# The merge of a two-layer scan network on eight cores: which gathers run ahead of the last barrier, and how large each is

## The chip, the cores and the metric

One Trainium2 chip, eight cores in two dies of four (cores 0 to 3 and 4 to 7). The metric is device time in microseconds (us) of the slowest core, from launch to the end. All eight cores run the same program: image = core // 4 of the batch of two, and each core runs one whole image through both layers and then writes one quarter of that image's output. There is no exchange between cores.

Five engines work beside each other: TensorE (PE, matrix products), VectorE (DVE), ScalarE (ACT), GpSimd (POOL) and SyncE (SP). DMAs are issued from the queues of SP and POOL; the indirect gathers, which pick rows of a DRAM tensor by a table of row numbers, are issued from POOL.

## The reference, cut to what matters

Layer 0 (a convolution and a selective scan) is computed before the part that the change touches. Layer 1 and its merge:

```python
# x: (2, 96, 96, 96), L = 96*96 = 9216 positions
s1 = x.transpose(0, 2, 3, 1).reshape(B, L, C)      # rows
s2 = x.transpose(0, 3, 2, 1).reshape(B, L, C)      # columns
s3, s4 = s1[:, ::-1], s2[:, ::-1]
def s6(x):
    u, (Bm, Cm), delta = lin(x, xw, xb), split(lin(x, bcw, bcb)), lin(x, dw, db)
    a = exp(-softplus(delta))                      # = sigmoid(-delta)
    h = scan(h = a * h + (1 - a) * Bm * u)          # 256 states, along L
    return lin(Cm * h, yw, yb)
y_cat = concat([s6(s1), s6(s2), s6(s3), s6(s4)], -1)   # 1024 wide
out = lin(lin(y_cat, mw, mb) * sigmoid(lin(y_cat, gw, gb)), ow, ob)
x = x + out
```

## The kernel before

The 256 states of the scan are two halves of 128 partitions (`ct` 0 and 1), and there are four directions (`NDIR`). The last part of the kernel has two stages with a barrier of all engines between them (`barrier(..., 3)`; each engine adds one to a semaphore and waits until all five have).

**Scan stage.** DVE runs 96 scans of 768 positions (`scan`, line 1457): first those of state half 0, mixed with some of half 1, then the remaining 36 of half 1 alone. Each result goes from a ring of six buffers to DRAM (`h_d[ct]`) by a store that SP issues as soon as the scan is done (line 767); a scan waits until the store of six scans earlier has landed. After scan number `first_half` (the end of half 0) SP also loads the merge weights, 2 MB (line 766).

While DVE runs the last 36 scans, POOL gathers what the merge needs of half 0. A core's quarter is cut into `PIECES` = 6 pieces of `TM` = 384 positions; `HALF_PIECES` = 3. `gather_x1(0)` issues four gathers of x1 (96 rows of three pieces each) and `gather_states(0, 0)` four of the states of half 0 (128 rows of three pieces each). Ahead of each is a `pace()` wait: one gather for every three scans. All eight are ahead of the barrier.

At the end of the scan stage ACT and DVE make x1's first piece (`high_x(0)`, `low_x(0)`: a value is split in a high and a low part, so that fp32r products keep fp32's exactness) and split the merge weights (lines 1208 and 1496). Then comes the barrier.

**Merge stage.** Behind the barrier POOL issues `gather_second(m)` for m = 0, 1, 2, that is four gathers of one piece each of state half 1 (12 in all, 128 rows of 1536 bytes each), with no waits between them; then twelve gathers of three pieces each for the second half of the quarter (`gather_x1(1)`, `gather_states(0, 1)`, `gather_states(1, 1)`), each paced by the number of mix products that PE has done (`merge_psum`).

For each piece m the engines do, in this order on their own queues:

- ACT: `high_x(m)` (line 1202), then `high_part(m)`, eight casts of y (line 1217), then the two gates of piece m-1 (line 1228).
- DVE: `low_x(m)` (line 1491), then `times_c(m)`, eight products of C and h (line 1513) with eight low parts (line 1504), then the closing of piece m-2 and the two products of piece m-1 (lines 1524 and 1537).
- PE: `mix(m, j)` for j = 0 to 3, each 24 matmuls (line 1912), and between them the products `project_c(m + 1, ...)` of the next piece in three portions of 9, 9 and 6 matmuls (line 1896).

PE's order is fixed in the code:

```python
project_c(0, 0, 2 * NDIR)
for m in range(PIECES):
    for j in range(4):
        mix(m, j)
        if m + 1 < PIECES:
            project_c(m + 1, *c_after[j])      # waits for low_x(m + 1): x1_split
        if m and j == 0:
            project(m - 1)
```

So the first portion of `project_c(1, ...)` stands between `mix(0, 0)` and `mix(0, 1)`. `high_x(m)` waits for x1's gathers (`merge_x1_in`, one count for pieces 0 to 2, one for 3 to 5); `times_c(m)` waits for the gathers of the states (`merge_in`).

Of the kernel before, what the change touches and what calls it, by code (L numbers as in the profile page):

```python
# [92 lines left out]
NDIR = 4  # L93
# [7 lines left out]
PIECES = 6  # L101
TM = LQ // PIECES
HALF_PIECES = PIECES // 2
# [11 lines left out]
def vmamba_then_s6(nc, x, win, wdw, wdv, v192, wxp, alog, dp, wdel, wout, w1, b1, yw, yb, wt, bm, ow, ob, const, inner,  # L115
                   pick, out):
    ctx = ExitStack()
    with ctx:
# [3 lines left out]
        def sem(name):  # L122
            return ctx.enter_context(nc.semaphore(name))
# [6 lines left out]
        h_d = [nc.dram_tensor(f"h{ct}_d", [NDIR, 128, L], F32).ap() for ct in range(NPASS)]  # L130
        x1_d = nc.dram_tensor("x1_d", [2, C, L], F32).ap()
# [132 lines left out]
        at_y, HALF_LOAD = at_first + 2 * WEIGHTS, HALF_PIECES * PIECE  # L264
        x_late, y0_late, *y1 = lay(0, [HALF_LOAD] * 4)
        _, m_w, y0_early, x_early = lay(at_first, [WEIGHTS, WEIGHTS, HALF_LOAD, HALF_LOAD])
        at_c = at_y + 2 * HALF_LOAD
        _, _, _, m_g, m_p = lay(at_tail, [PIECE, 2 * PIECE, 2 * PIECE, 2 * TM, 2 * TM])
        at_x_hi, at_y_hi, at_x_lo = at_tail, at_tail + PIECE, at_tail + 5 * PIECE + 4 * TM
        assert at_c + 2 * LAT <= 4 * L and at_x_lo + PIECE <= ARENA  # L270
        m_w = m_w.rearrange("p (k m) -> p k m", k=8)
        w_hi, w_lo = (part_at(f"w_{i}", at_first + i * WEIGHTS, [128, 8, 2 * LAT]) for i in range(2))
        y_half = [[v.rearrange("p (k t) -> p k t", k=NDIR) for v in y] for y in ((y0_early, y0_late), y1)]
# [4 lines left out]
        x_half = [v[0:C].rearrange("p (k t) -> p k t", k=NDIR) for v in (x_early, x_late)]  # L278
# [4 lines left out]
        def by_ways(v):  # L283
            return v.rearrange("p (e o) t -> p e o t", o=2)

        def x_piece(m):

            m, v, last = m % HALF_PIECES, x_half[m // HALF_PIECES], 2 * HALF_PIECES - 1
            return v.rearrange("p (e o) (u t) -> p e (o u) t", o=2, t=TM)[:, :, m:last - m + 1:last - 2 * m, :]
# [4 lines left out]
        def y_piece(of, ct, m, k):  # L294
            return of[ct][m // HALF_PIECES][:, k, m % HALF_PIECES * TM:(m % HALF_PIECES + 1) * TM]
# [134 lines left out]
        merge_in = [[sem(f"merge_in_{ct}_{p}") for p in range((2, 4)[ct])] for ct in range(NPASS)]  # L430
        merge_x1_in = [sem(f"merge_x1_in_{p}") for p in range(2)]
# [4 lines left out]
        merge_psum = sem("merge_psum")  # L436
# [6 lines left out]
        def leave(eng):  # L443
            eng.drain().then_inc(phase_done, 1)

        def enter(eng, index):
            eng.wait_ge(phase_done, ENGINES * (index + 1))

        def barrier(eng, index):

            leave(eng)
            enter(eng, index)

        def wait(eng, semaphore, count):

            if count > 0:
                eng.wait_ge(semaphore, count)
# [323 lines left out]
        def _(pool):  # L781
# [72 lines left out]
            def gather(to, of, pieces, column, arrived):  # L854
                rows = of.rearrange("o c (q t) -> (o c q) t", t=pieces * TM)
                numbers = (picked if pieces == 1 else picked_thirds)[0:to.shape[0], column:column + 1]
                pool.indirect_dma_start(to, None, rows, bass.IndirectOffsetOnAxis(ap=numbers, axis=0)).then_inc(arrived, 16)

            def gather_states(ct, s):
                for k in range(NDIR):  # L860
                    pace()
                    gather(y_half[ct][s][:, k, :], h_d[ct], HALF_PIECES, s * HALF_PIECES * NDIR + k, merge_in[ct][-1 if s else 0])

            def gather_second(m):
                for k in range(NDIR):
                    gather(y_piece(y_half, 1, m, k), h_d[1], 1, m * NDIR + k, merge_in[1][m])

            def gather_x1(s):
                for d in range(NDIR):
                    lowest = (s + 1) * HALF_PIECES - 1 if d % 2 else s * HALF_PIECES  # L870
                    pace()
                    gather(x_half[s][:, d, :], x1_d, HALF_PIECES, (PIECES + lowest) * NDIR + d, merge_x1_in[s])
# [13 lines left out]
            steps = iter(range(2 * NDIR))  # L886

            def pace():
                pool.wait_ge(l1_scanned, first_half + 3 * next(steps))

            gather_x1(0)
            gather_states(0, 0)
            barrier(pool, 3)
            steps = iter(range(3 * NDIR))

            def pace():
                wait(pool, merge_psum, next(steps) * 2 // 3)

            for m in range(HALF_PIECES):
                gather_second(m)  # L900
            gather_x1(1)
            gather_states(0, 1)
            gather_states(1, 1)
# [3 lines left out]
        def _(act):  # L907
# [289 lines left out]

            def high_x(m):

                act.wait_ge(merge_x1_in[m // HALF_PIECES], 16 * NDIR)  # L1200
                wait(act, merge_c_psum, 2 * NDIR * m)
                act.copy(by_ways(x_hi), x_piece(m)).then_inc(x1_high, 1)

            act.wait_ge(l1_scanned, len(scans))
            high_x(0)
            act.wait_ge(merge_weights_in, 16)
            for i in range(2 * NDIR):
# [25 lines left out]
        def _(dve):  # L1233
# [157 lines left out]
            def add_residual(u):  # L1391
                c, _, at = unit(u)
                m, psum = NCH - 1 - c, bank[6 + u % 2]
                ahead, behind = x_of(c, at), x_of(m, T - UT - at)
                dve.wait_ge(post_out, u + 1)
                for third in {c // 6, m // 6}:
                    dve.wait_ge(post_x_in[third], 16)
                dve.tensor_tensor(ahead, psum[0:C, 0:UT], ahead, ALU.add).then_inc(x1_ready, 1)
                dve.tensor_tensor(behind, psum[0:C, UT:T][:, ::-1], behind, ALU.add).then_inc(x1_ready, 1)
# [100 lines left out]
            def low_part(m, n):  # L1500

                ct, k = parts[n]
                dve.wait_ge(y_high, 2 * NDIR * m + n + 1)
                dve.tensor_tensor(y_piece(y_low, ct, m, k), y_piece(y_half, ct, m, k), y_hi[m % 2][:, n, :].bitcast(F32),
                                  ALU.subtract).then_inc(y_split, 1)

            def times_c(m):

                for n, (ct, k) in enumerate(parts):
                    y, use = y_piece(y_half, ct, m, k), 2 * NDIR * m + n  # L1510
                    dve.wait_ge(merge_in[ct][min(m, HALF_PIECES) if ct else m // HALF_PIECES], 16 * NDIR)
                    dve.wait_ge(merge_c_psum, use + 1)
                    dve.scalar_tensor_tensor(y, bank[5 + use % 3][:, 0:TM], b1s[:, 6 + ct:7 + ct], y,  # L1513
                                             ALU.add, ALU.mult).then_inc(merge_y, 1)
                    if n >= 2:
                        low_part(m, n - 2)
                low_part(m, 2 * NDIR - 2)
                low_part(m, 2 * NDIR - 1)
# [502 lines left out]
```

## Time and profile before

| what | us |
|---|---|
| median of 3 runs | 2773.04 |
| lowest and highest run | 2770.88, 2804.62 |
| the profiled execution, its own time | 2770.29 |
| its span on the slowest core (core 0) | 2768.4 |
| spans of the eight cores | 2760.8 to 2768.4 |

The span runs from the first to the last instruction of a core; the profiled execution took 1.9 us more than the longest of them. All times of rows below are us from the start of a core's span. Where nothing else is said, rows are of core 0. A row of a timeline gives start, duration, engine, line, operation, output<-inputs with shapes, and in brackets how long the engine idled before it and what released it. L857 is the line in the helper `gather`, so all gathers have that line; `picked_thirds` is the table for gathers of three pieces, `picked` that for one piece.

### The profile page before, as it was taken

The numbers are of one execution on the slowest core, as the hardware profiler recorded it, in microseconds if no ns is written. First come the engines' busy times: TensorE is split into PE (matmuls) and PEld (weight loads), VectorE is DVE, ScalarE is ACT, GpSimd is POOL, SyncE is SP. The second block draws the span as 40 slices with busy tenths as digits, with TensorE's granted clock in tenths as the row PEclk, the third lists the DMA queues.
The fourth block names the chain that finished last, engine by engine and source line by source line (L and its number), as shares of the span: only waits on it lengthen the run. The fifth ranks groups of instructions, "written<-read, shape, count | busy, mean of one in ns | idle before, by whom it ended". The sixth has DMA issues, their size and how long they took to land.

```text
span 2768.4 us, 43412 instructions; the slowest of 8 cores (2760.8 to 2768.4 us)
## 1 busy us (share of the span) xinstructions
PE 2274.4 (82%) x13662; PEld 1666.3 (60%) x13662; DVE 2579.2 (93%) x2455; ACT 2330.8 (84%) x3899; POOL 2288.0 (83%) x909
## 2 busy tenths in 40 slices
PE   4888888887888888888888888888888667887599
PEld 1746666666666666666666666666666556544398
DVE  5969999999999999999999999999999997798953
ACT  3349999999999999999999999999999888577632
POOL 2249999999999999999999999999999994442220
PEclk9989999999999999999999999999999999998599
DMA  3331111121111211112121121211111335345840
GB/s 94 119 114 43 58 51 53 45 65 58 44 54 51 66 39 62 54 45 75 47 74 52 56 69 47 65 51 62 61 44 62 84 100 177 99 170 201 263 121 11
DMA packets 71882, 215.09 MB, mean 78 GB/s; under 512 B 11548, under 2 KB 16550, under 8 KB 70855
## 3 DMA queue, kind: packets, MB, share of 16 engines
q1 hardware_dynamic: 67300, 198.86, 22.6%
q0 software_dynamic: 3392, 12.98, 1.5%
q8 instruction: 113, 1.85, 0.3%
q14 instruction: 113, 0.93, 0.1%
q10 hardware_dynamic: 964, 0.47, 0.1%
HBM read 136.35 MB, written 75.92 MB: 77 GB/s over the span
## 4 chain that ended last, share of the span: by engine, by line
ACT 28%; PE 19%; issue 18%; DVE 16%; POOL 15%; DMA 3%; ACTq 1%; DVEq 0%; POOLq 0%; SPq 0%
POOL arena L821 12%; ACT banks L1036 11%; ACT arena L1046 9%; DVE arena L1363 8%; PE banks L1738 6%; PE banks L1733 4%; PE banks L1912 4%; DVE arena L1287 3%; DVE arena L1457 2%; DVE arena L1351 2%; ACT arena L1022 1%; ACT arena L986 1%; ACT arena L1030 1%; POOL arena L800 1%; ACT arena L1026 1%
## 5 line engine op out<-in xcount | busy, mean ns | idle before, releaser
L1363 DVE TENSOR_TENSOR_SCAN arena<-banks,carry,arena 128x512 f32<-128x512 f32 x1728 | 2046.6, 1261 | 12.4 <-ACT banks L1036 9.3
L821 POOL TENSOR_TENSOR arena<-arena 128x1536 f32<-128x1536 f32 x576 | 1996.4, 3836 | 0.0
L1738 PE MATMUL banks<-cst,arena 128*128 128x128 f32 x10584 | 1350.2, 276 | 356.0 <-DVE arena L1363 170.7
L1738 PEld LDWEIGHTS banks<-cst,arena 128*128 128x128 f32 x10584 | 1169.2, 141 | 773.8 <-DVE arena L1363 572.6
L1036 ACT ACTIVATE banks<-arena,aneg 128x512 f32<-128x512 f32 x1728 | 1196.0, 692 | 110.7 <-DVE arena L1363 107.4
L1046 ACT ACTIVATE arena<-banks,cct 128x384 f32<-128x384 f32 x1152 | 649.9, 564 | 6.0 <-PE banks L1738 5.3
L1733 PE MATMUL banks<-arena,cst 128*128 128x512 f32 x612 | 314.4, 595 | 0.7 <-ACT arena L986 0.7
L800 POOL TENSOR_TENSOR arena<-arena 128x1024 f32<-128x1024 f32 x54 | 147.4, 2731 | 33.6 <-DVE arena L1325 33.6
L1457 DVE TENSOR_TENSOR_SCAN arena<-arena 128x768 f32<-128x768 f32 x66 | 117.5, 1806 | 3.6 <-DMA h_d<-arena 0.9
L1647 PE MATMUL banks<-arena,wdl 97*128 97x512 f32 x216 | 110.2, 594 | 0.6 <-ACT cct L982 0.3
L1875 PE MATMUL banks<-arena 96*128 96x384 f32 x288 | 108.2, 530 | 2.4 <-DVE arena L1437 2.4
L1861 PE MATMUL banks<-arena,cst 128*128 128x480 f32 (+1 forms) x192 | 75.7, 555 | 38.7 <-DVE arena L1457 38.7
L1912 PE MATMUL banks<-y_hi,w 128*128 128x384 f32 x384 | 103.5, 343 | 0.0
L1287 DVE SCALAR_TENSOR_TENSOR arena<-arena,taps 128x2304 f32<-128x2304 f32 x32 | 97.3, 3077 | 0.6
L1217 ACT CAST y_hi<-arena 128x384 fp32r<-128x384 f32 x48 | 24.5, 513 | 86.5 <-DVE arena L1513 81.5
L1733 PEld LDWEIGHTS banks<-arena,cst 128*128 128x128 f32 x612 | 92.6, 191 | 2.3 <-ACT arena L986 1.5
L807 POOL COPY carry<-arena 128x12 f32<-128x12 f32 x144 | 84.0, 584 | 8.0 <-DVE arena L1363 8.0
L1875 PEld LDWEIGHTS banks<-arena 96*128 96x128 f32 x288 | 59.4, 210 | 48.4 <-issue 10.0
L878 POOL TENSOR_TENSOR arena<-arena 128x384 f32<-128x384 f32 x24 | 33.3, 1395 | 65.6 <-ACT arena L1165 65.6
L1861 PEld LDWEIGHTS banks<-arena,cst 128*128 128x128 f32 x192 | 37.9, 258 | 75.8 <-issue 74.5
L1179 ACT COPY arena<-arena 128x1536 f32<-128x1536 f32 x24 | 68.2, 2841 | 15.5 <-DVE arena L1457 15.5
L792 POOL TENSOR_TENSOR x_rows_lo<-arena,x_rows_hi 97x588 fp32r<-97x588 f32 x12 | 29.7, 2488 | 57.9 <-ACT x_rows_hi L957 57.9
(169 smaller groups left out, 1868.9 us busy)
## 6 DMA issues: line engine op xcount, KB each, us to landing
arena<-bc_d SPq DMA_DIRECT2D x144, 512.0 KB, 3.7
h_d<-arena SPq DMA_DIRECT2D x96, 384.0 KB, 2.4
y_d<-arena SPq DMA_DIRECT2D x17, 768.0 KB, 6.5
arena<-y_d SPq DMA_DIRECT2D x17, 768.0 KB, 6.6
arena<-u_d SPq DMA_DIRECT2D x36, 256.0 KB, 3.9
z_d<-arena SPq DMA_DIRECT2D x27, 256.0 KB, 2.3
arena<-z_d SPq DMA_DIRECT2D x9, 768.0 KB, 8.0
u_d<-arena SPq DMA_DIRECT2D x4, 1152.0 KB, 6.0
```

The source lines that it names most:

```text
L800: pool.tensor_tensor(du[:, m % 2, ks, :], dt[:, m % 2, ks, :], u_of(m, pair), ALU.mult).then_inc(du_ready, 2)
L821: pool.tensor_tensor(dbu[:, g % DBU_RING, ks, :], du[:, c % 2, ks, :], b, ALU.mult).then_inc(dBu_ready, 1)
L1036: act.activation(DA[k % 2][:, :], dt[:, c % 2, k, :], ACT.Exp, scale=aneg[:, n * KT + k:n * KT + k + 1]) \
L1046: act.activation(sc[:, use % SC_RING, :], P[b % 2][:, 0:UC], ACT.Copy, scale=cct[:, c % 3, b, n:n + 1]) \
L1287: dve.scalar_tensor_tensor(rows, moved, taps[:, set_, tap:tap + 1], rows, ALU.mult, ALU.add) \
L1363: dve.tensor_tensor_scan(h[:, g % H_RING, k, :], DA[k % 2][:, :], dbu[:, g % DBU_RING, k, :], carry[:, n, k:k + 1], ALU.mult, ALU.add).the ...
L1457: dve.tensor_tensor_scan(l_h[:, n % HRING, :], a, v, start, ALU.mult, ALU.add).then_inc(l1_scanned, 1)
L1733: pe.matmul(delta_bank(m, i)[:, :], ident, part[:, i % 2, :], start=False, stop=True, skip_group_check=True) \
L1738: return pe.matmul(to, of, ident, start=first, stop=True, is_transpose=True, skip_group_check=True)
L1861: mm = pe.matmul(to[:, at:at + n_], ident, of, start=True, stop=True)
L1875: pe.matmul(bank[i % 2 * 3 + j][:, 0:R4], l_w[:, w * 128:(w + 1) * 128], xr[:, r * R4:(r + 1) * R4], start=True, stop=True).then_inc(l1_ps ...
L1912: mm = pe.matmul(bank[j][:, 0:TM], w, y, start=(n + i == 0), stop=(n == 2 * NDIR - 1 and i == 2))
```

## The change

The gathers of x1 and of state half 0 for the first three pieces are no longer one gather per direction with three pieces in it, but three gathers with one piece each. Those of piece 0 stay ahead of the barrier (eight gathers, with the old pacing). Those of pieces 1 and 2 move behind the barrier, and the order there becomes: four of half 1 for piece 0; then for piece 1 four of x1, four of half 0 and four of half 1; then the same twelve for piece 2; none of these has a pace wait. All twelve of a piece count on one semaphore, `merge_in[1][m]`, and `high_x(m)` and `times_c(m)` wait for the full count of twelve. The twelve paced gathers for pieces 3 to 5 follow; their pace begins at two done mix products and rises by one for every two gathers, where it began at none and rose by two for every three.

```diff
+            def gather_first(m, arrived):
+                for k in range(NDIR):
+                    pace()
+                    gather(y_piece(y_half, 0, m, k), h_d[0], 1, m * NDIR + k, arrived)
+
+            def gather_x1_piece(m, arrived):
+                for d in range(NDIR):
+                    slot = HALF_PIECES - 1 - m if d % 2 else m
+                    pace()
+                    gather(x_half[0][:, d, slot * TM:(slot + 1) * TM], x1_d, 1, (PIECES + m) * NDIR + d, arrived)
...
-            gather_x1(0)
-            gather_states(0, 0)
+            gather_x1_piece(0, merge_x1_in[0])
+            gather_first(0, merge_in[0][0])
             barrier(pool, 3)
+
+            def pace():
+                pass
+
+            gather_second(0)
+            for m in range(1, HALF_PIECES):
+                gather_x1_piece(m, merge_in[1][m])
+                gather_first(m, merge_in[1][m])
+                gather_second(m)
             steps = iter(range(3 * NDIR))
 
             def pace():
-                wait(pool, merge_psum, next(steps) * 2 // 3)
-
-            for m in range(HALF_PIECES):
-                gather_second(m)
+                wait(pool, merge_psum, 2 + next(steps) // 2)
+
             gather_x1(1)
...
             def high_x(m):
 
-                act.wait_ge(merge_x1_in[m // HALF_PIECES], 16 * NDIR)
+                act.wait_ge(merge_in[1][m] if 0 < m < HALF_PIECES else merge_x1_in[m // HALF_PIECES],
+                            16 * NDIR * (3 if 0 < m < HALF_PIECES else 1))
...
-                    dve.wait_ge(merge_in[ct][min(m, HALF_PIECES) if ct else m // HALF_PIECES], 16 * NDIR)
+                    if 0 < m < HALF_PIECES:
+                        dve.wait_ge(merge_in[1][m], 16 * NDIR * 3)
+                    else:
+                        dve.wait_ge(merge_in[ct][min(m, HALF_PIECES) if ct else m // HALF_PIECES], 16 * NDIR)
```

## Rows read from the trace of the kernel before

**Rows 1.** Head of the page: the span, and each engine's busy time.

```profile
span 2768.4 us, 43412 instructions; the slowest of 8 cores (2760.8 to 2768.4 us)
PE 2274.4 (82%) x13662; PEld 1666.3 (60%) x13662; DVE 2579.2 (93%) x2455; ACT 2330.8 (84%) x3899; POOL 2288.0 (83%) x909
```

**Rows 2.** The chain that ended last: start, duration, what, around the barrier.

```profile
2621.69 1.86 DVEq L444
...
2627.58 3.57 DMA arena<-h_d,picked
...
2631.85 1.33 PE banks L1896 x3
2633.17 6.37 PE banks L1912 x24
2639.54 1.59 PE banks L1896 x9
2641.13 4.16 PE banks L1912 x24
...
2660.46 1.59 PE banks L1896 x9
```

**Rows 3.** Timeline of POOL, 2540 to 2690: the gathers.

```profile
2561.29 1.12 POOL L857 DMA_INDIRECT arena<-x_d,picked_thirds  x1 [21.62 <-DMA h_d<-arena]
...
2589.96 2.19 POOL L857 DMA_INDIRECT arena<-h_d,picked_thirds  x1 [2.94 <-DVE arena L1457]
2623.81 0.95 POOL L857 DMA_INDIRECT arena<-h_d,picked  x1 [31.67 <-DVEq L444]
...
2629.16 0.95 POOL L857 DMA_INDIRECT arena<-h_d,picked  x1 [0.30 <-issue]
...
2637.30 2.00 POOL L857 DMA_INDIRECT arena<-h_d,picked  x1 [0.30 <-issue]
...
2640.86 0.93 POOL L857 DMA_INDIRECT arena<-x_d,picked_thirds  x1 [0.30 <-issue]
...
2673.56 0.94 POOL L857 DMA_INDIRECT arena<-h_d,picked_thirds  x1 [3.52 <-PE banks L1912]
```

**Rows 4.** Timeline of ACT: the high parts of x1, pieces 1, 2 and 3.

```profile
2635.23 1.47 ACT L1202 CAST x<-arena 96x1536 fp32r<-96x1536 f32 x1
...
2654.71 1.47 ACT L1202 CAST x<-arena 96x1536 fp32r<-96x1536 f32 x1
...
2676.93 1.47 ACT L1202 CAST x<-arena 96x1536 fp32r<-96x1536 f32 x1
```

**Rows 5.** Timeline of DVE: first wait for a gather, x1's low part, piece 3.

```profile
2631.17 0.62 DVE L1513 SCALAR_TENSOR_TENSOR arena<-banks,b1s,arena 128x384 f32<-128x384 f32 x1 [2.14 <-DMA arena<-h_d,picked]
...
2636.72 1.75 DVE L1491 TENSOR_TENSOR x<-arena,x 96x1536 fp32r<-96x1536 f32 x1 [0.55 <-issue]
...
2691.36 0.61 DVE L1513 SCALAR_TENSOR_TENSOR arena<-banks,b1s,arena 128x384 f32<-128x384 f32 x1
```

**Rows 6.** Windows: length, busy of PE, PEld, DVE, ACT, POOL; PE clock; DMA; GB/s.

```profile
2628.00:2629.00 1.00, 1.00 (x7) 0.85 (x6) 1.00 (x3) 0.52 (x2) 0.86 (x1) 1.00 0.60 174
...
2631.00:2632.00 1.00, 0.15 (x1) 0.15 (x1) 0.83 (x2) 0.17 (x1) 0.70 (x2) 0.50 0.50 169
...
2636.00:2637.00 1.00, 1.00 (x5) 1.00 (x4) 0.45 (x2) 0.69 (x1) 1.00 (x1) 0.50 0.64 158
...
2638.00:2639.00 1.00, 1.00 (x7) 1.00 (x6) 0.48 (x1) 0.00 (x0) 1.00 (x1) 1.00 0.31 123
```

**Rows 7.** Waits, 2540 to 2616: total, times, longest.

```profile
DVE arena L1457 <- DMA h_d<-arena: 5.3, 4, 4.0
```

**Rows 8.** Windows, as rows 6: the last scans, while the gathers run.

```profile
2560.00:2600.00 40.00, 23.83 (x56) 13.51 (x56) 38.41 (x23) 28.60 (x14) 14.10 (x8) 0.54 1.03 324
```

**Rows 9.** One line's instructions: landing of gathers issued from 2620 on.

```profile
DMA to landing us min/median/max: 4.5/5.3/8.0
```

**Rows 10.** Timeline of POOL on core 1: the fifteenth gather behind its barrier.

```profile
2639.26 0.91 POOL L857 DMA_INDIRECT arena<-x_d,picked_thirds  x1 [4.09 <-remote]
```

## Prediction

> **What bounds the kernel now.** I read the head of the page first: DVE is busy 93% of the span [rows 1], but that is a mean over stages, and the change touches only the last 200 us. So I followed the chain that ended last through that stretch. Up to the barrier it is DVE's scans and the splitting of the merge weights; the barrier itself ends at 2623.55. Then comes one wait for a gather (3.57 us from its issue to its landing), and from 2631.85 on PE without a gap to the end: mix products, portions of the next piece's products, mix products again [rows 2]. In the merge PE is the bound, and its order is fixed, so whatever makes one of its products late moves the end by the same amount. The question is whether the gathers that move behind the barrier arrive before PE wants them.
>
> POOL's timeline shows what a gather costs. The eight ahead of the barrier start between 2561.29 and 2589.96, held back by the pace, and POOL then waits 31.67 us at the barrier for DVE [rows 3]: there they are free for POOL. Behind the barrier a gather takes 0.95 us and the next starts 0.30 us later, so 1.25 us each; eight in a row from the fifth (2629.16) to 2640.86 took 11.70, that is 1.46 each, of which 1.05 is the one that took 2.00 us, issued while DVE ran x1's low part [rows 3, 5].
>
> **Removed ahead of the barrier.** Each of eight gathers shrinks to a third. Four of 96 rows and four of 128 rows, 4608 bytes a row, are 4.13 MB; 2.75 MB of it goes. The count of instructions and the pace stay. POOL gains nothing there, since it waits at the barrier anyway. What can gain is DVE, which waits for the stores of its ring: 5.3 us between 2540 and 2616, but 4.0 of it in one wait [rows 7] that ended before the first gather of this core, at 2561.29 [rows 3]. So 1.3 us lies beside the gathers. Bounds: nothing, or 2.75 MB at the 324 GB/s that the DMA engines moved while they were full (share 1.03) [rows 8], 8.5 us. I take 1.3, since DVE was busy 38.41 of those 40 us [rows 8] and cannot be sped up by more than it idled.
>
> **Moved behind the barrier.** The four gathers for piece 0 keep their place, and so does the wait of 2.14 us for them [rows 5]. In the fifth place, where half 1 of piece 1 stood, now come twelve for piece 1, and all twelve have to land before ACT may start x1's high part of piece 1. Their issue: the fifth starts at 2629.16, the sixteenth eleven spacings later. The spacing is 1.25 at least and 1.46 as it was; I take 1.30, near the low end, because the stretched one came beside DVE's low part of x1, which now itself waits for these gathers. 2629.16 + 14.3 = 2643.5, and 3.57 from issue to landing as for the last one of piece 0 [rows 2]: 2647.0. (The large gathers behind the barrier landed after 4.5 to 8.0, median 5.3 [rows 9]; the pieces are a third of them, so I take the 3.57 and keep 8.0 as the far end.)
>
> Then the chain is serial: ACT's high part 1.47 [rows 4], DVE's low part 1.75 [rows 5], about 0.1 of semaphores: PE can start the first portion for piece 1 at 2650.3. Now it starts at 2639.54, straight behind the 24 products of the first mix [rows 2], because ACT made that high part at 2635.23 from data long there [rows 4]. **PE stands still for 10.8 us.** Nothing fills it: behind the waiting portion stand mix(0, 1) and all the rest in PE's order, behind ACT's wait its casts and gates, behind DVE's its products, all of which follow PE.
>
> **The clock.** Windows of 1 us show what a pause does: PE was granted 1.00 (2.4 GHz) at 2628, 0.50 (1.2 GHz) at 2631, after a pause in which it did nothing, still 0.50 at 2636 and 1.00 again by 2638, having worked since 2631.85 [rows 2, 6]. So behind the new pause PE starts at the lower level. The price: the 24 products of the first mix took 6.37 us, the next 24 at the full level 4.16, so 2.2 for the mix, and a little more for the products before it; at most half of the 5.6 us of work at the low level, 2.8. I take 2.5. Bounds: 0, if the clock stays up; 5.7, if the whole portion and the mix behind it (1.59 + 4.16 [rows 2]) run at half speed.
>
> **What costs nothing, and what covers it.** The twelve gathers for piece 2 follow: twelve more spacings of 1.30 put their last landing at 2662.6. ACT's high part of piece 2 runs at 2654.71 now [rows 4], and 13.3 later, 2668.0, after the change: covered by 5.4 us. If that cover were gone, each microsecond more would again be one of PE. The paced gathers for pieces 3 to 5 come later on POOL (from some 2660 instead of 2640.86). Their last one still waits for the seventh mix product in both kernels (2673.56 now [rows 3]), so it moves with PE; landing after at most 8.0 it is 9.8 ahead of DVE's first use at 2691.36 [rows 5, 9]. x1's second half, held to the third mix product (2641.13 + 4.16, then again 1.59 + 4.16 [rows 2]: 2651.0 now, some 2664 then), has landed by 2673, where ACT wants it at 2676.93 + 13.3 [rows 4]. The new waits of ACT and DVE replace old ones one for one. The sixteen additional gathers are 20 us of POOL, which has nothing else there.
>
> **The sum.** 10.8 + 2.5 - 1.3 = 12.0 us later. The profiled execution took 2770.29 us, its span 2768.4; so 2782.3. The median of the runs shown, 2773.04, is 2.75 above that execution, so the same sum on the median is 2785.0; I forecast **2783 us**, 0.4% up.
>
> **Rivals.**
>
> *A, the gathers land in turn (slower).* If a small gather does not overlap the next, each of the 24 takes its 3.57 us from issue to landing. The last for piece 2 lands 85.7 after 2629.16, at 2714.8; plus 3.3 for the two parts of x1, PE begins piece 2 at 2718.1 instead of 2660.46, 57.6 late; with the clock's price twice and the gain of 1.3, 2831.6 us, over 2% slower. Piece 2 begins to decide when a gather's turn is above 1.72 us. For it: DMA engines are busy about half of the time for only a gather per 1.25 us [rows 6]. Against it: the four gathers for piece 0 were issued from 2623.81 on and the last landed at 2631.15, 7.3 us for all four, where in turn they would need 14.3. The Trainium skill (DMA: Bandwidth & Descriptors, Rules for kernel authors) speaks against cutting transfers: many small ones are to be joined into a large one; and its fit in the section Anatomy of one DMA — SWDGE (gpsimd) path is some 2.0 us for each DMA plus the bytes at 436 GB/s. By that page a piece of 196.6 KB costs 2.45 us, an estimate, and 24 paid in turn would make about 2805 us; for the first four gathers the same would be 9.8 us, and the trace has 7.3, so here the fixed parts overlap at least in part. I give A 0.06.
>
> *B, the memory is relieved by more than DVE's own waits show (not slower).* All cores stop moving 2.75 MB each. If the scans' last 40 us are paced by the full DMA engines, the barrier comes up to 8.5 us earlier, the result is 10.8 + 2.5 - 8.5 = 4.8 over 2770.3, that is 2775.1, no different from the median of now; above 13.3 us it would be faster. For it: share 1.03 [rows 8] and the wait of 4.0 [rows 7], which other cores' gathers may lengthen. Against it: this core's DVE idled 1.6 us of those 40. Chance 0.08.
>
> *C, POOL's own code comes late.* On core 1 the fifteenth gather behind the barrier waited 4.09 us for something remote, while its neighbours start 0.3 apart [rows 10]. After the change the fifteenth is one of the twelve for piece 1. If that happens on the slowest core, 12.0 + 4.1: 2786.4. On core 0 nothing of the kind stands in the trace. Chance 0.08.
>
> That the edit does nothing is out: one count of twelve cannot be passed by fewer. That PE keeps its clock is my forecast less 2.5, 2779.8.
>
> **How the numbers follow.** The forecast has 0.78, A 0.06, B 0.08, C 0.08. Low end: B, 2775. High end: from 2782.3, spacing of 1.46 (+1.8), landing in 8.0 (+4.4), no relief (+1.3), clock at its far bound (+3.2), and 2.75 for the median over the profiled execution: 2796. C lies inside; A is left out, and part of B. Two per cent of this kernel is 55 us, about what one measurement tells from no change. Only A at its full price is above that: slower 0.025. Faster by over 2% needs 55 us before the barrier, which no row holds: 0.01. Within 2%: 0.965.
>
> **What would show it.** In the trace after: behind the barrier sixteen gathers 1.25 to 1.46 apart; ACT's second high part of x1 at about 2647, behind a wait for the gathers of several microseconds, instead of 2635; one gap of PE of about 10.8 us behind the first 24 mix products, a low granted clock behind it, and none between later pieces; DVE's waits for stores about 1 us shorter between 2560 and 2600. Wrong would be: no gap there (the gathers land faster than they can be issued by these rows), a second gap ahead of piece 2 (A), or a barrier that comes more than 3 us earlier on most cores (B).

## The result and the profile after

The median after is 2794.49 us over 20 runs (2787.52 to 2825.11), beside 2773.35 over 20 runs of the kernel before on the same chip. The ratio is 1.0065, with a 95% interval of 1.0043 to 1.0087: 18 us, or 0.65%, slower, well inside 2%. The forecast was 2783 with a range of 2775 to 2796: the time lies in the range, near its end, 11.5 above the forecast. By the ratio, 18 us stand against the sum's 12.0, so the sum was about 6 us short. (Ratios here leave out executions in which the chip ran a die visibly slower; plain medians hold them.)

The first view is the spans by core with the mean granted clock. Before, the eight spans lay between 2760.8 and 2768.4.

```profile
core 3: 2793.1 us, clock 0.968
...
die 0 (median of its cores): 2786.8 us, clock 0.968
die 1 (median of its cores): 2776.9 us, clock 0.971
```

The two dies differ by 10 us. So there are two stories, and I read one core of each. For comparing cores I use the barrier (POOL's first gather behind it) and the time **from the barrier to the end**, the core's span less the barrier. Before it was 143.4 to 144.9 us on cores 4 to 7, now it is 159.5 to 160.8: 16 more. On cores 0 to 3 it was 143.8 to 150.0, now 163.2 to 173.3.

**Cores 4 to 7 do what was forecast.** The chain of waits of core 4 (start, duration, what), answering [rows 2]:

```profile
2617.08 0.94 POOL arena L857
...
2636.77 3.06 DMA arena<-h_d,picked
2639.85 1.48 ACT x L1221
2641.36 1.77 DVE x L1510
2643.17 3.25 PE banks L1918 x9
2646.42 4.78 PE banks L1934 x24
...
2658.17 9.45 PE banks L1934 x48
```

The sixteenth gather (2636.77) lands 3.06 us after its issue, the two parts of x1 follow, and PE begins piece 1's first portion 26.1 us behind the barrier; in the kernel before core 4 did so after 15.7 (2635.87, its barrier at 2620.20). The mean of the four cores moved by 11.2, from 14.6 to 25.8. Timelines of POOL (the fifth and the sixteenth gather) and of ACT (the second high part), answering [rows 3, 4]:

```profile
2622.42 0.93 POOL L857 DMA_INDIRECT arena<-x_d,picked  x1 [0.30 <-issue]
...
2636.77 0.95 POOL L857 DMA_INDIRECT arena<-h_d,picked  x1 [0.30 <-issue]
...
2639.85 1.47 ACT L1221 CAST x<-arena 96x1536 fp32r<-96x1536 f32 x1 [11.32 <-DMA arena<-h_d,picked]
```

Eleven spacings in 14.35 us are 1.30 each. The clock of core 4, in windows of 10 us (busy time of PE, PEld, DVE, ACT, POOL; PE's granted clock; DMA share; GB/s), answering [rows 6]:

```profile
2640.00:2650.00 10.00, 6.83 (x28) 6.83 (x29) 4.07 (x5) 2.86 (x4) 7.87 (x8) 0.62 0.43 121
2650.00:2660.00 10.00, 10.00 (x57) 10.00 (x57) 5.38 (x11) 2.72 (x6) 6.84 (x8) 0.94 0.69 186
2660.00:2670.00 10.00, 10.00 (x50) 9.60 (x49) 5.19 (x8) 3.11 (x5) 4.42 (x4) 0.81 0.80 206
...
2690.00:2700.00 10.00, 10.00 (x52) 9.21 (x51) 3.52 (x7) 2.05 (x4) 0.00 (x0) 0.91 0.00 0
```

The low level behind the pause is there, but PE then does not stay at 1.00: with no idle time it is granted 0.81 between 2660 and 2670. The 48 mix products took 9.45 us there, where core 4 needed 8.32 before.

**On cores 0 to 3 something else comes on top.** The chain of core 3, the slowest:

```profile
2628.59 6.70 PE banks L1934 x24
2635.29 9.98 issue
2645.27 3.25 PE banks L1918 x9
2648.52 1.28 PE banks L1934 x4
2649.80 1.73 issue
2651.53 0.48 PE banks L1934
2652.01 2.43 issue
2654.45 0.48 PE banks L1934
...
2663.91 4.13 PE banks L1934 x12
```

The pause of 9.98 is the forecast one. But in the second mix PE goes from product to product with 1.7 to 2.4 us of "issue" between them, waiting for nothing that the profile shows, from 2649.80 to 2664. DVE's timeline of the same core:

```profile
2643.46 1.75 DVE L1510 TENSOR_TENSOR x<-arena,x 96x1536 fp32r<-96x1536 f32 x1 [9.36 <-ACT x L1221]
2664.13 1.67 DVE L1535 SCALAR_TENSOR_TENSOR arena<-banks,b1s,arena 128x384 f32<-128x384 f32 x3 [18.91 <-remote]
```

DVE waits 18.91 us for the products of piece 1, the first of which by PE's records ended at 2646.60, 17.5 us before DVE goes on, and the third at 2648.52; "remote" says that the release came from nothing recorded at that time. So PE runs slowly, and what it has done is told late. I call this **late PE** below. It ends on core 3 some nine microseconds after the last of the 28 gathers in a row (2654.80) was issued. Cores 0 to 2 show it too (waits of 9.3, 15.6 and 17.5 us), cores 4 to 7 not at all. The profiled execution, 2794.94, is 24.7 above that of before: the slowest core's barrier came 3.9 earlier (2619.9 on core 3, 2623.8 on core 0) and its time to the end was 28.7 longer (173.3 for 144.6).

### The profile page after: what moved, and what is told of

It is laid out like the page before. It is cut to its first block, busy times and chain, and to the rows that moved or that the text cites. A ratio compares the mean times of both kernels' runs of the same rounds, so it can differ in the third digit from the quotient of the medians.

```text
span 2793.1 us, 43428 instructions; the slowest of 8 cores (2773.1 to 2793.1 us)
## 1 busy us (share of the span) xinstructions
PE 2285.0 (82%) x13662; PEld 1672.8 (60%) x13662; DVE 2578.0 (92%) x2455; ACT 2331.5 (83%) x3899; POOL 2308.2 (83%) x925
## 4 chain that ended last, share of the span: by engine, by line
ACT 13%; PE 13%; issue 9%; DVE 9%; POOL 8%; DMA 1%; DVEq 0%; ACTq 0%; POOLq 0%; SPq 0%
POOL arena L821 6%; ACT banks L1054 5%; ACT arena L1064 4%; DVE arena L1382 4%; PE banks L1934 4%; PE banks L1760 3%; DVE arena L1476 3%; PE banks L1755 2%; PE banks L1897 1%; DMA x_d<-arena 1%; PE banks L1918 1%; DVE arena L1370 1%; ACT arena L1040 1%; POOL arena L800 1%; ACT arena L1004 1%
## 5 line engine op out<-in xcount | busy, mean ns | idle before, releaser
L1382 DVE TENSOR_TENSOR_SCAN arena<-banks,carry,arena 128x512 f32<-128x512 f32 x1728 | 2045.9, 1257 | 13.7 <-ACT banks L1054 11.2
L821 POOL TENSOR_TENSOR arena<-arena 128x1536 f32<-128x1536 f32 x576 | 1976.0, 3510 | 0.0
L800 POOL TENSOR_TENSOR arena<-arena 128x1024 f32<-128x1024 f32 x54 | 130.9, 2424 | 30.8 <-DVE arena L1344 30.8
L1535 DVE SCALAR_TENSOR_TENSOR arena<-banks,b1s,arena 128x384 f32<-128x384 f32 x48 | 28.8, 614 | 71.4 <-PE banks L1918 48.3
L1934 PEld LDWEIGHTS banks<-y_hi,w 128*128 128x128 f32 x384 | 74.4, 200 | 9.7 <-issue 9.7
```

Source lines behind the costliest of these rows:

```text
L800: pool.tensor_tensor(du[:, m % 2, ks, :], dt[:, m % 2, ks, :], u_of(m, pair), ALU.mult).then_inc(du_ready, 2)
L821: pool.tensor_tensor(dbu[:, g % DBU_RING, ks, :], du[:, c % 2, ks, :], b, ALU.mult).then_inc(dBu_ready, 1)
L1382: dve.tensor_tensor_scan(h[:, g % H_RING, k, :], DA[k % 2][:, :], dbu[:, g % DBU_RING, k, :], carry[:, n, k:k + 1], ALU.mult, ALU.add).the ...
L1934: mm = pe.matmul(bank[j][:, 0:TM], w, y, start=(n + i == 0), stop=(n == 2 * NDIR - 1 and i == 2))
```

## The experiments

**The theories.** W: only the wait for twelve gathers costs, with its clock. S: a long row of gathers, one every 1.2 to 1.3 us, makes PE late on cores 0 to 3. B, the prediction's rival: memory relieved ahead of the barrier. All kernels were timed beside the kernel before; "to the end" is from the barrier to the end, by core, in the profiled execution; "row" is the longest unbroken row of gathers behind the barrier on core 3.

| kernel | median us | ratio to before (95%) | row | to the end, cores 0-3 | cores 4-7 |
|---|---|---|---|---|---|
| before | 2773.35 | 1 | 14 | 143.8-150.0 | 143.4-144.9 |
| after | 2794.49 | 1.0065 (1.0043-1.0087) | 28 | 163.2-173.3 | 159.5-160.8 |
| e1_own_counts | 2791.46 | 1.0021 (0.9987-1.0056) | 28 | 162.3-169.7 | 144.3-144.7 |
| e2_pieces_ahead | 2770.95 | 0.9983 (0.9948-1.0017) | 14 | 143.7-146.0 | 143.5-147.8 |
| e3_left_out | 2772.52 | 0.9981 (0.9946-1.0017) | 14 | 144.5-150.6 | 143.3-144.2 |
| e4_piece2_held | 2792.01 | 1.0042 (1.0008-1.0076) | 16 | 164.4-166.5 | 156.8-157.5 |
| e5_two_ahead | 2784.56 | 1.0049 (1.0019-1.0080) | 22 | 153.9-175.9 | 143.3-160.6 |
| e6_two_ahead_held | 2784.42 | 1.0035 (1.0005-1.0066) | 18 | 159.0-160.8 | 143.6-144.7 |
| e7_small_rows | 2806.25 | 1.0091 (1.0051-1.0130) | 30 | 163.9-171.5 | 143.3-143.9 |
| e8_large_at_once | 2785.45 | 1.0054 (1.0029-1.0080) | 24 | 151.3-162.1 | 143.3-143.7 |
| e9_sixteen_rows | 2792.42 | 1.0070 (1.0049-1.0091) | 30 | 165.8-171.5 | 143.3-144.5 |
| e10_small_spread | 2782.74 | 1.0047 (1.0024-1.0070) | 18 | 156.9-158.9 | 143.4-144.5 |
| e11_second_held | 2769.72 | 0.9988 (0.9947-1.0030) | 8 | 143.4-144.3 | 143.3-144.3 |
| e12_before_held | 2771.34 | 1.0003 (0.9968-1.0039) | 8 | 143.6-144.2 | 143.4-145.2 |

The kernels before of the four sets had medians of 2781.66 (e1 to e4), 2772.68 (e5 to e8), 2773.86 (e9 to e11) and 2771.32 (e12).

**e1_own_counts: the wait taken away, the row kept.**

```diff
-                gather_x1_piece(m, merge_in[1][m])
-                gather_first(m, merge_in[1][m])
+                gather_x1_piece(m, piece_in[m - 1])     # ACT waits for these four alone
+                gather_first(m, piece_in[m + 1])
```

> The gathers stay where the change put them, but x1 and the states of half 0 of pieces 1 and 2 count on semaphores of their own, so ACT's high part of piece 1 waits for four gathers and not for twelve. Wait theory (the loss is PE's wait for twelve landings and the low clock behind it): the gap of PE behind its first 24 mix products, some 10 us, is gone or under 2 us, and with the earlier barrier the time is 2767 to 2771. Signal theory (in addition PE's completion signals reach the other engines 4 to 13 us late on cores 0 to 3 while small gathers follow each other behind the barrier): the gap goes, but cores 0 to 3 still stand some 10 us in the first 50 us of the merge, 2776 to 2782.

On cores 4 to 7 PE's pause is gone and the time to the end is that of before: theory W holds there, and it is worth the whole 16 us. The chain of core 4, where the first portion of piece 1 stands straight behind the first mix again:

```profile
2623.01 6.43 PE banks L1940 x24
2629.44 1.60 PE banks L1924 x9
```

On cores 0 to 3 the pause is gone as well (piece 1 begins 15.0 to 15.5 us behind the barrier), but late PE takes its place and the time of the slowest core hardly moves: the longest span of cores 0 to 3 has a median of 2789.6 over e1's 12 executions, beside 2769.5 over the 35 of the kernel before. The ratio alone would not show it, since its interval holds 1. The median of 2791.46 is above both expected ranges.

**e2_pieces_ahead and e3_left_out: what the cut gathers cost ahead of the barrier.** e2 puts all 24 single pieces there, one per scan instead of one per three, and behind the barrier it is the kernel before. e3 is the changed kernel without the sixteen moved gathers: pieces 1 and 2 of x1 and of half 0 are never fetched.

```diff
             gather_first(0, merge_in[0][0])
+            for m in range(1, HALF_PIECES):             # e2
+                gather_x1_piece(m, piece_in[m - 1])
+                gather_first(m, piece_in[m - 1])
             barrier(pool, 3)
```

> All gathers of x1 and of half 0 are single pieces, as in the change, but all 24 stay ahead of the barrier, one for every scan; behind it the order is that of the kernel before. Wait theory: no gap of PE, same time as before within 0.15%, 2769 to 2775. If cutting a gather in three cost time by itself (24 issues of POOL beside the scans, more small packets beside the stores), the barrier would come later by up to 16 times 2.2 us / number of lanes it blocks, that is visible as more waits of DVE for stores, and the time would be above 2776.

> The change ahead of the barrier alone: the gathers of x1 and half 0 for pieces 1 and 2 are left out altogether (those pieces are computed from what lies in the buffers), and behind the barrier everything stands as in the kernel before. It prices the relief of the memory. By the prediction's term, 1.3 us: 2769 to 2770. By the barrier of the changed kernel, which came 3.9 us earlier on the latest core: 2766 to 2767. By rival B, 8.5: 2762.

Neither differs from before by more than its interval. The profiles tell more. DVE's waits for stores between 2540 and 2616 were 2.2 to 7.4 us a core in three to seven waits before or with large gathers ahead (the kernel before, e12), mean 4.2 and 4.9; with single pieces they are 1.2 to 3.8, nearly always one wait, mean 2.2 (after), 2.3 (e2) and 2.3 (e3). Core 0 in the changed kernel and in e2 (total, times, longest), answering [rows 7]:

```profile
DVE arena L1476 <- DMA h_d<-arena: 1.5, 1, 1.5
DVE arena L1479 <- DMA h_d<-arena: 3.1, 1, 3.1
```

The one wait that is left lies ahead of the core's first gather, as the 4.0 of [rows 7] does. Beside the gathers the waits were 1.8 us a core in the kernel before and 2.3 in e12, with large gathers, and are 0 to 0.1 with small ones. So some 2 us come from the smaller gathers, and none of it from the bytes, since e2 moves all of them ahead of the barrier. Rival B's mechanism falls.

**e4_piece2_held: a gap in the row.**

```diff
             for m in range(1, HALF_PIECES):
+                if m == 2:
+                    pool.wait_ge(merge_y, 2 * NDIR + 1)
                 gather_x1_piece(m, merge_in[1][m])
```

> The changed kernel with one more wait of POOL: the twelve gathers for piece 2 begin when DVE has done its first product of piece 1. The wait of PE for piece 1 is as in the changed kernel. Wait theory: 2789 to 2793 as the changed kernel, or up to 2 us more where piece 2 lands late. Signal theory: no gathers run while PE's first portion for piece 1 and the mix behind it are under way, so the signals come in time on cores 0 to 3 and the time falls to that of cores 4 to 7, 2779 to 2784.

The slowest core stays at 2785: a miss for the size. But late PE moved: its pauses now lie 40 to 48 us behind the barrier, beside piece 2's gathers, and not from 30 on. And cores 4 to 7 show the clock by itself: PE's pause as in the changed kernel, then 1.00.

```profile
2640.00:2650.00 10.00, 6.45 (x28) 6.45 (x29) 4.07 (x5) 3.01 (x4) 3.21 (x4) 0.64 0.11 32
2650.00:2660.00 10.00, 10.00 (x59) 10.00 (x59) 5.46 (x11) 2.80 (x6) 7.56 (x9) 1.00 0.52 147
2660.00:2670.00 10.00, 9.98 (x54) 9.04 (x53) 5.65 (x9) 3.70 (x6) 7.86 (x8) 1.00 0.74 189
```

These are the windows of core 4 of e4, in the columns of above. The mean of cores 4 to 7 to the end is 157.1 there, 13.0 above before: 11.1 of pause (piece 1 begins 25.7 us behind the barrier) and 1.9 of clock.

**e5_two_ahead and e6_two_ahead_held: twenty gathers without a wait on them, in one row or two.** Pieces 0 and 1 go ahead, only piece 2 stays behind the barrier; e6 holds piece 2's twelve to the second mix product.

```diff
             gather_second(0)
             gather_second(1)
+            wait(pool, merge_psum, 2)                   # e6 only
             gather_x1_piece(2, piece_in[1])
             gather_first(2, piece_in[1])
             gather_second(2)
```

> Pieces 0 and 1 of x1 and of half 0 are gathered ahead of the barrier, one gather per scan; behind it twenty small gathers in a row: half 1 of pieces 0 and 1, then the twelve of piece 2. Theory 1 (the wait alone: a piece that has landed in time costs nothing): piece 2's gathers are issued until 25 us behind the barrier and landed at 28, ACT's high part of piece 2 runs at 30, so nothing waits; from the barrier to the end 143 to 146 us on all cores, time as before, about 0.998 to 1.000. Theory 2 (a row of more than some sixteen small gathers behind the barrier delays PE on cores 0 to 3): cores 4 to 7 as in theory 1, cores 0 to 3 with pauses of PE from about 19 us behind the barrier, 150 to 160 us to the end; time 5 to 12 us above the kernel before, 1.002 to 1.004.

> As e5_two_ahead, but POOL waits for the second mix product (some 20 us behind the barrier) before the twelve gathers of piece 2, so that eight and then twelve stand in a row and not twenty. x1 and half 0 of piece 2 would land about 32 us behind the barrier, their two parts of x1 be done at 35, PE wants them at 38: no wait. Theory 1: as e5_two_ahead, no difference. Theory 2: the pauses of PE on cores 0 to 3 shrink or vanish, 144 to 150 us to the end, time as before.

e5 is slower, as S expected. On cores 2 to 5 its lengths say little, because PE was granted 0.81 there for the rest of the merge; cores 0 and 1, back at 1.00 by 2670, need 153.9 and 160.4 us to the end. The pauses of PE stand only on cores 0 to 3, from 18 to 27 us on. e6 missed: the held twelve joined the paced gathers behind them to a row of 18, and late PE came there, from 32 us on. Cores 4 to 7: nothing. So a wait in front of a row does not help if the row stays long.

**e7_small_rows, e9_sixteen_rows, e8_large_at_once: bytes, rows or gathers?** e7 is e2 with sixteen unused gathers of 32 bytes a row in the places of the moved ones; e9 the same with 16 rows each; e8 is e2 with the twelve large gathers issued at once.

```diff
             for m in range(HALF_PIECES):
+                if m:                                   # e7; e9 with partitions 0:16
+                    for n in range(2 * NDIR):
+                        gather_tiny((m - 1) * 2 * NDIR + n)
                 gather_second(m)
...
-                wait(pool, merge_psum, next(steps) * 2 // 3)
+                pass                                    # e8
```

> All 24 single pieces are gathered ahead of the barrier as in e2_pieces_ahead; in the places that the sixteen moved gathers have behind the barrier stand sixteen gathers of the same 128 rows, but 32 bytes a row instead of 1536, whose data nobody uses. So the row behind the barrier is 28 gathers long as in e1_own_counts, with 12/28 of the bytes. If the number of gathers (their issue, descriptors and completion counts) delays PE on cores 0 to 3: pauses from 18 to 42 us behind the barrier as in e1_own_counts, 160 to 170 us to the end there, time 1.002 to 1.006. If the bytes do it: as e2_pieces_ahead, 144 to 148 us, 0.998 to 1.000.

> As e2_pieces_ahead (twelve small gathers behind the barrier), but the twelve large gathers for pieces 3 to 5 follow at once instead of being held to PE's mix products: 24 in a row, with 36 pieces' bytes in the last twelve. If the bytes in flight delay PE on cores 0 to 3: pauses of PE from about 18 us behind the barrier until the last has landed (some 40 us), at least as long as in e1_own_counts, 165 us or more to the end; time 1.004 to 1.010. If the number in a row does it: pauses of the size of e1_own_counts or a little less, 155 to 168 us. If neither: 144 to 148 us, the pace of the large gathers buys nothing.

> e7_small_rows with 16 rows in each of the sixteen unused gathers instead of 128. The count of gathers in the row behind the barrier (28) and of their completions stays, the count of rows moved falls from 28 x 128 to 12 x 128 + 16 x 16. If what delays PE on cores 0 to 3 goes by the gather (its issue or its completion): as e7_small_rows, 164 to 172 us from the barrier to the end there, time about 1.005 to 1.009. If it goes by the row: like e2_pieces_ahead or a little more, 144 to 150 us, 0.998 to 1.001. Cores 4 to 7: 143 to 145 us in either case.

e7 and e9 settle it for the sixteen added gathers (the other twelve of the row kept their size): with almost no bytes in them, and with an eighth of the rows, late PE is as long as in e1, where they are full, and e2, without them, has next to none. Both went as the theory by gathers expected; e7's ratio of 1.0091 is above its range. The chain of core 3 in e7 (start, duration, what):

```profile
2640.21 2.43 issue
2642.65 0.48 PE banks L1950
2643.13 2.43 issue
2645.56 0.48 PE banks L1950
...
2659.39 3.86 PE banks L1950 x12
```

and of its core 7 at the same work, with a row of gathers at least as long:

```profile
2631.87 1.85 PE banks L1934 x9
2633.71 4.19 PE banks L1950 x24
```

In core 3's windows the DMA engines were 0.26 busy between 2630 and 2650, when PE did least:

```profile
2630.00:2650.00 20.00, 4.76 (x16) 3.39 (x17) 0.74 (x1) 0.00 (x0) 15.74 (x16) 0.64 0.26 69
```

So it goes by the gather, not by what it moves. e8 agrees: 24 in a row, twelve of them three times as large, cost less than e7's 30.

**e10_small_spread: a spread that did not spread.** e7's sixteen unused gathers in pairs with others, each pair held to a product.

```diff
+            for k in range(NDIR):
+                pool.wait_ge(merge_c_psum, 2 * NDIR + k + 1)
+                gather_tiny(k)
+                gather(y_piece(y_half, 1, 2, k), h_d[1], 1, 2 * NDIR + k, merge_in[1][2])
...
-                wait(pool, merge_psum, next(steps) * 2 // 3)
+                wait(pool, merge_psum, (n := next(steps)) * 2 // 3)
+                gather_tiny(NDIR + n)
```

> e7_small_rows with its sixteen unused gathers (128 rows of 32 bytes) spread: eight gathers in a row behind the barrier, then four pairs of one unused gather and one of half 1 of piece 2, each held to a product of piece 1, then the other twelve unused ones each ahead of one of the paced large gathers. The same number in all, no long row. If a row without pauses is what delays PE on cores 0 to 3: pauses of PE at most as in the kernel before, 144 to 150 us from the barrier to the end, time 0.998 to 1.001. If the number of gathers in the merge does it, wherever they stand: 160 us or more, time 1.004 or above.

The time came out between: 157 to 159 us on cores 0 to 3. POOL's timeline of core 3 shows why:

```profile
2626.14 0.95 POOL L860 DMA_INDIRECT arena<-h_d,picked  x1 [0.27 <-issue]
2632.40 0.94 POOL L880 DMA_INDIRECT tiny<-h_d,picked  x1 [5.31 <-PE banks L1936]
2633.61 0.94 POOL L860 DMA_INDIRECT arena<-h_d,picked  x1 [0.27 <-issue]
...
2652.95 0.94 POOL L860 DMA_INDIRECT arena<-h_d,picked_thirds  x1 [0.27 <-issue]
2660.06 0.94 POOL L880 DMA_INDIRECT tiny<-h_d,picked  x1 [6.17 <-remote]
```

One wait of 5.31 behind the eighth gather, then eighteen in a row: a pair takes 2.4 us to issue and PE's products come faster. As an experiment on spreading it failed; as one on a row of 18 it agrees with e6.

**e11_second_held and e12_before_held: the row cut short.** The four gathers of half 1 of piece 2 are held to products, without the unused ones: 8, 3 and 7 in a row. e11 is e2 with that, e12 the kernel before with that alone.

```diff
-            for m in range(HALF_PIECES):
-                gather_second(m)
+            gather_second(0)
+            gather_second(1)
+            for k in range(NDIR):
+                pool.wait_ge(merge_c_psum, 2 * NDIR + k + 1)
+                gather(y_piece(y_half, 1, 2, k), h_d[1], 1, 2 * NDIR + k, merge_in[1][2])
```

> e2_pieces_ahead with the four gathers of half 1 of piece 2 held one by one to products of piece 1: eight gathers in a row behind the barrier, not twelve. Theory of the row: the late signals that e2_pieces_ahead and the kernel before still have on cores 1 and 3 (up to 6 us) shrink to under 2, from the barrier to the end 143 to 146 us on all cores; the slowest core gains at most that, 0.996 to 0.999. Otherwise as e2_pieces_ahead. A loss if piece 2's half 1 arrives late: its last gather would start some 28 us behind the barrier and land at 31, before PE wants piece 2 at 38, so none is expected.

> The kernel before with one edit: the four gathers of half 1 of piece 2 held one by one to products of piece 1, so that eight gathers stand in a row behind the barrier and not twelve. Theory of the row: PE's late signals on cores 1 and 3 are gone, DVE and POOL wait there for nothing remote, 143 to 146 us from the barrier to the end on all cores; before it is 150.0 on core 1 and 145.9 on core 3. The time of the slowest core moves by as much as those cores set it: 0.997 to 1.000. If the cutting ahead of the barrier was what helped in e11_second_held, the late signals stay.

In e12 the 4.67 us that core 1 of the kernel before waited in DVE's timeline,

```profile
2632.34 0.62 DVE L1513 SCALAR_TENSOR_TENSOR arena<-banks,b1s,arena 128x384 f32<-128x384 f32 x1 [4.67 <-remote]
```

are gone, and so is the wait of POOL in [rows 10]. DVE on core 1 of e12 waits for PE's recorded products again:

```profile
2635.14 1.69 DVE L1516 SCALAR_TENSOR_TENSOR arena<-banks,b1s,arena 128x384 f32<-128x384 f32 x3 [1.82 <-PE banks L1899]
```

All eight cores need 143.4 to 145.2 us to the end. e12's time does not move, since cores 0 to 3 with the longest way to the end (core 1, 150.0) were not those with the latest barrier (core 0, 2623.8). e11 has both the smaller gathers ahead and the short row: its median is 4 us below before's beside it, but the interval (0.9947 to 1.0030) holds 1, so a gain is not shown.

## Why the prediction was right, and where not

- **The wait (10.8): right.** On cores 4 to 7 PE's first portion of piece 1 moved by 11.2 us against the barrier (10.4 on core 4), with 1.30 per gather as forecast and 3.06 to landing for 3.57. PE stood still for 10.2 to 12.8, and e1 gave the whole loss there back.
- **The clock (2.5, bounds 0 and 5.7): the size was off.** Where PE goes back to 1.00 behind the pause it costs 1.9 (e4, cores 4 to 7). In the changed kernel the same cores lost 16.0 in all, so 4.8 beside the pause. PE has no second gap there, so this is the clock, granted at 0.81 to 0.97 in several later windows of 10 us, which the step, ending with the first mix, left out. Why those stretches came in one kernel and not in the other no run tells.
- **Relief ahead of the barrier (1.3): small, as said, and for another reason.** The waits beside the gathers, 1.8 us a core (1.3 on core 0, as read), are gone, and the mean barrier came at 2617.1 for 2619.8. What I subtracted, 2.75 MB taken away, is not it: e2 moves the same bytes and its waits fall the same. What e2, e3 and the changed kernel share is gathers a third as large. The sign that I gave for rival B, a barrier more than 3 us earlier on most cores, was met (five of eight), but it does not speak for B: in e2, with no byte taken away, four of eight are, with a mean of 2618.2, and e12, the same as the kernel before ahead of the barrier, has a mean of 2620.7, so about 1 us of such a mean is scatter. B's 8.5 did not come.
- **Pieces 2 to 5 at no cost: right on cores 4 to 7** (no second gap of PE), wrong on cores 0 to 3.
- **Rival A, gathers in turn: did not come.** Sixteen at 1.25 to 1.31 us each by the mean of a core, with 3 us to landing, overlap. The Trainium skill's advice to join many small transfers (DMA: Bandwidth & Descriptors, Rules for kernel authors) held in its direction on cores 0 to 3, but by the number of gathers behind each other and not by their fixed times added up; in the scan stage 24 small ones cost nothing beside eight large ones (e2).
- **The step that failed: "The sixteen additional gathers are 20 us of POOL, which has nothing else there."** On cores 0 to 3 they cost PE 9 us more than on the others. The sign was in the trace, and I misread it. I gave the 4.09 us of [rows 10] to POOL's code (rival C). That gather waits for a mix product, and on the same core DVE had waited 4.67 us for PE until seven microseconds before; on core 3 two such waits, 6.57 of DVE and 2.26 of POOL, end 0.12 apart (2636.72 and 2636.84). It is late PE, seen from two engines. In e12, with POOL's code and its gathers the same in number and kind, neither wait is left; so it was the row. I had read the queue's own cost (POOL is free there) and not what a row twice as long does to PE.

With the sizes measured in the profiled executions the sum for cores 4 to 7 is 11.2 + 4.8 - 2.7 = 13.3. All executions agree: the longest span of these cores has a median of 2780.8 (20 executions), beside 2767.8 in the kernel before (35 beside e1), 13.0 more. The longest span of cores 0 to 3 is 2789.4: late PE puts them 8.6 behind the others, and that, with the clock, is what the forecast was short of.

That the time still lies in the range is partly luck. The room at its high end was made for a wider spacing, a landing in 8.0, no relief and more of the clock. The first three did not come, the clock took 2.3 of its 3.2, and late PE, which no term held, filled the rest.

**Still open.** Why only cores 0 to 3, and by what way a gather delays PE. It isn't bytes (e7), rows (e9) or PE's work (core 7 of e7 does the same). Cores 0 to 3 are one die and hold one image, and no run separates the two; it was these cores in each set of runs with a long row, on three different chips. The odd cores among them are hit harder: they issue a gather every 1.22 us, the even ones every 1.25, and in e7, e8 and e9 they need 4 to 11 us longer to the end; but cores 5 and 7 issue as fast as 1 and 3 and show nothing.

The traces themselves differ in the same way. The gathers behind the barrier add 16 each to their semaphores. In the changed kernel the traces of cores 4 to 7 hold all 640 of these updates, those of cores 0 to 3 only 230 to 300; in the kernel before it is all 384, and 196 to 241. So cores 0 to 3 lose records, and more of them with the longer row. They also lose them in e11 (217 to 272 of 384 are there), without late PE, so this shows no cause, but it makes the way of the records a suspect.

Two statements of the Trainium skill bear on this and are not tested by any run here. A DMA issued from GpSimd gets a count of one from all 16 engines, whatever its shape (the Trainium skill, DMA: Bandwidth & Descriptors, Why a DMA increments its semaphore by 16 and not by 1); that would make the gather the unit, as e7 and e9 measured. And the block that writes profile records always holds its producers back inside rather than lose one (the Trainium skill, NOTIFIC — the notification-queue block, Overflow: three behaviours, one of which stalls the engine); if late PE comes from there, it belongs to the profiled executions. Holding back alone would lose no record, though, and on cores 0 to 3 records are missing. Every execution timed here has the spans of its cores on record, so how much late PE an execution without records has is open too.

## What to carry to other kernels

Data that a waiting engine needs first should have a count of its own: one semaphore for twelve gathers made four wait for all, and was worth 16 us on four cores (and next to nothing on the slowest, as long as the row stayed). Look for waits released by something "remote" on any core, not only the slowest, and ask which counter each of them waits on before naming a cause: two engines that wait for the same producer can show one cause. And where a profile shows late PE, as on cores 0 to 3 here, cap the number of gathers issued in a row behind each other, by holding them to the consumer's progress at a rate below their issue rate. There rows of 8 were harmless; 14 or 15 cost 0 to 7 us; 16 and 14 with 7.8 us between them 7 to 9 (e4); 18 some 13 to 16; 28 to 33 some 18 to 28 where nothing else held PE.

## What the runs showed of the hardware

- In the recorded executions a long row of gathers from POOL delays TensorE on cores 0 to 3: on core 3 of the changed kernel 0.73 to 2.9 us from one product to the next in place of 0.17 (4.19 us for 24 on core 7 of e7), and a completion told 17.5 us late. For sixteen gathers added to the row it made little difference whether they moved 1536 or 32 bytes a row, and 128 rows or 16 (e1, e7, e9). On cores 4 to 7 rows of up to 40 gathers had no effect.
- With large gathers beside them the scans' stores kept DVE waiting 1.8 us a core on the mean (kernel before); with the same bytes in gathers of a third the size, three times as many, it was 0.1 (e2).
- PE was granted 0.81 to 0.97 while it was busy without a pause, in several windows of 10 us on cores 4 to 7 of the changed kernel, and 0.81 for the rest of the merge on cores 2 to 5 of e5, while the other four cores of e5 were granted 1.00 from 2670 on.
